# New turn strings for four engines, and VectorE's attention chains on the link semaphore

## The diff under test

Some digits of the four turn strings change places; each string keeps its length and its count of each digit. VectorE's attention code drops the semaphores top_ready, slot_step and fin_step. Where it waited on them for its own last instruction, it now calls the stream's Link, which raises and awaits one semaphore that counts on through all stages. One wait, on top_ready ahead of null_d, falls away.

```diff
--- before.py
+++ after.py
@@ -88,22 +88,22 @@
 
 TURNS = {
     "vector": (
-        "004003333333330333303121000200021000331000201001111111111011010011100010010001100000000001101111111111111111"
+        "004003333333330333303121002000021000331000201001111111111011010011100010010001100000000001101111111111111111"
         "100000010011100000010001000100101110011101110101100001101001000110000111101001000111000110101111001001100100"
-        "110001110001100000010101101011101110011111110011101111110001100010000110001000100101001001111010010110111101"
+        "110001110001100000010101101011101110011111110011101111110001100010000110001000100101001001111011000110111101"
         "111111111"),
     "scalar": (
-        "002222020220200000100000130300031011131101111111011131010000013133111111000000000000000000100111011111110111"
+        "002222020220200000100000130300031011131101111111011113010000013133111111000000000000000000100111011111110111"
         "111101101001000010000000100001101110111011111010111000010000010000100001010011010001100101101111011100110000"
-        "111111111111110111100000000000000000000010010111111111110111111111101010000100000001000000101010001001110011"
+        "111111111111110111100000000000000000000001010111111111011111111111011010000100000001000000101010001001110011"
         "10010111101111111111111111"),
     "gpsimd": (
-        "001000212110000021221111100200002020022121211221111010100011100010000201020011100101001111111111000001111100"
+        "001000201211000021221111100200002020022121211221111010100011100010000201020011100101001111111111000001111100"
         "1000000001010111111111"),
     "tensor": (
         "000000000000120000000000001001000001000101110111111111111011111111111111101000010000000010010011100001010011"
-        "010001011000011100110001110111001111011011111011011001100100100100000001000000000100000101001011111101011111"
-        "011111010111000100101011110100000000100000100000100000100100011100010111110110000100011000001011111101111011"
+        "010001011000011100110001110111001111011011111011011001100100100100000000000100000101001000001011111101011111"
+        "011110110111000100101011110100000000100000100000100000100100011100010111110010001100011000001101111101111011"
         "111110111001100001111111001111100111100100110001000101001011010001100110010101111001011101110011111011111101"
         "101010010100100000100000000000100100000100000010010000111000100111111101001101011000100101111011111111111111"
         "11111111111111111"),
@@ -467,8 +467,8 @@
 
 
 ATTN_SEMS = ("proj_psum proj_copied rotary_step qkv_ready hi_staged lo_staged slots_clear stage_ready null_prod null_score "
-             "kq_psum kq_copied s1_full s1_read top_ready slot_step slots_ready max_psum q2_ready s2_full s2_biased p_raw "
-             "from_pool pv_done o_copied ob_psum null_in for_pool fin_step rows_biased att_ready aT_psum aT_ready out_psum")
+             "kq_psum kq_copied s1_full s1_read slots_ready max_psum q2_ready s2_full s2_biased p_raw "
+             "from_pool pv_done o_copied ob_psum null_in for_pool rows_biased att_ready aT_psum aT_ready out_psum")
 HALF_HEADS = H // 2
 
 
@@ -755,7 +755,7 @@
             v.tensor_tensor(at[:, T:HC], at[:, T:HC], f.bias_k(h, P), ALU.add).then_inc(s.from_pool, 1)
 
 
-def attn_dve(nc, dve, s, g, f, n, b):
+def attn_dve(nc, dve, s, g, f, link, n, b):
     w, v = s.attn, nc.vector
 
     def maxima(h):
@@ -776,10 +776,8 @@
             if half == 0:
                 dve.wait_ge(s.null_score, 1)
             nulls = w.null_s[:, :].rearrange("p (t h) -> p t h", h=H)[:, :, here]
-            v.tensor_tensor(w.top[:, :, here], w.top[:, :, here], nulls, ALU.max).then_inc(s.top_ready, 1)
-            dve.wait_ge(s.top_ready, half + 1)
-        v.tensor_scalar(at[:, :, :, KQ:KQ + 1], top, -1.0, None, ALU.mult).then_inc(s.slot_step, 1)
-        dve.wait_ge(s.slot_step, 2 * b + half + 1)
+            link(v.tensor_tensor(w.top[:, :, here], w.top[:, :, here], nulls, ALU.max))
+        link(v.tensor_scalar(at[:, :, :, KQ:KQ + 1], top, -1.0, None, ALU.mult))
         v.scalar_tensor_tensor(out=at[:, :, :, KQ + 1:KQ + 2], in0=top, scalar=-1.0, in1=at[:, :, :, KQ:KQ + 1].bitcast(fp32),
                                op0=ALU.mult, op1=ALU.subtract).then_inc(s.slots_ready, 1)
 
@@ -824,7 +822,6 @@
             place_maxima(h // HALF_HEADS)
     if f.null:
         yield
-        dve.wait_ge(s.top_ready, 2)
         v.tensor_tensor(w.null_d[:, :], w.null_s[:, :], w.top[:, :, :].rearrange("p t h -> p (t h)"), ALU.subtract).then_inc(s.null_in, 1)
     else:
         for h in range(H):
@@ -843,11 +840,9 @@
     num, den = sums[:, :, :, 0:HD], sums[:, :, :, HD]
     if f.null:
         v.tensor_tensor(w.num[:, :, :, :], num, w.nulls[:, :, :, :], ALU.add)
-        v.tensor_tensor(w.den[:, :, :], den, w.null_p[:, :].rearrange("p (t h) -> p t h", h=H), ALU.add).then_inc(s.fin_step, 1)
-        dve.wait_ge(s.fin_step, 1)
+        link(v.tensor_tensor(w.den[:, :, :], den, w.null_p[:, :].rearrange("p (t h) -> p t h", h=H), ALU.add))
         num, den = w.num[:, :, :, :], w.den[:, :, :]
-    v.reciprocal(w.rden[:, :, :], den).then_inc(s.fin_step, 1)
-    dve.wait_ge(s.fin_step, 2 if f.null else 3)
+    link(v.reciprocal(w.rden[:, :, :], den))
     v.tensor_tensor(heads(w.att[:, :, :]), num, w.rden[:, :, :].unsqueeze(3).broadcast_to([P, ST, H, HD]), ALU.mult).then_inc(s.att_ready, 1)
     yield
     dve.wait_ge(s.out_psum, b + 1)
@@ -1120,7 +1115,7 @@
             links = [Link(dve, s.link) for s in streams]
             before = {"attn0": (load_attn, FOR_ATTN), "ffn1": (load_later, LATER)}
             in_turn("vector", [of_stream(s, dve, lambda s, f, n, c: ffn_dve(nc, dve, s, g, f, links[s.number], n, c),
-                               lambda s, f, n, b: attn_dve(nc, dve, s, g, f, n, b), before) for s in streams]
+                               lambda s, f, n, b: attn_dve(nc, dve, s, g, f, links[s.number], n, b), before) for s in streams]
                     + [prepare(), split_lo(dve, v, f0), constants()])
 
         @block.scalar

```

## The program it belongs to

```python
x = x + 0.5 * _L0_ffn_ref(_layernorm(x), gate_w, w_up, w_down, expert_bias)
x = x + _L0_attn_ref(_layernorm(x), wq_sem, wk_sem, wq_geo, wk_geo, wv, wo, k_sem_null, k_geo_null, v_null)
x = x + 0.5 * _L0_ffn_ref(_layernorm(x), ...)
x = x + 0.5 * _L1_ffn_ref(_layernorm(x), W_gate, W1, b1, W2, b2)
x = x + _L1_attn_ref(_layernorm(x), qkv_w, qkv_b, proj_w, proj_b, rel_pos_emb)
x = x + 0.5 * _L1_ffn_ref(_layernorm(x), ...)
# layer 0 ffn, for each expert e:
w_t = jnp.sum(jnp.where(sel == e, top_scores, 0.0), axis=-1)
h = jnp.square(jax.nn.relu((xf * w_t[:, None]) @ wu.T))
acc = acc + h @ wd.T
```

## Where the time went without the edit

| | |
|---|---|
| time, median of 3 runs | 298.96 us (298.48 to 299.33) |
| the profiled execution: span of the slowest core (core 1) | 297.8 us (cores 295.5 to 297.8) |
| median span of the dies | 296.2 and 296.7 us, granted clock 0.850 and 0.859 |
| TensorE busy | 262.1 us, 88% |
| VectorE busy | 216.9 us, 73% |
| ScalarE busy | 195.3 us, 66% |
| GpSimd busy | 146.4 us, 49% |
| chain that ended last | PE 64%, DVE 10%, ACT 6%, SPq 6%, issue 4%, POOL 4%, DMA 4% |

### One profiled run, no edit

The page is one execution under the profiler, slowest core; times in us unless marked ns, Lnnn a source line. Parts: engine busy times, 40 slices in busy tenths (PEclk is TensorE's granted clock), DMA queues, the critical chain, the costliest instruction groups (busy, mean ns, idle before and its releaser), DMA issues.

```text
span 297.8 us, 5928 instructions; the slowest of 8 cores (295.5 to 297.8 us)
## 1 busy us (share of the span) xinstructions
PE 262.1 (88%) x1992; PEld 225.5 (76%) x1992; DVE 216.9 (73%) x776; ACT 195.3 (66%) x397; POOL 146.4 (49%) x189
## 2 busy tenths in 40 slices
PE   2399698878899879989999999978989599999995
PEld 1399588557566669789999999937556388999995
DVE  3799776589734467788878778967986549888672
ACT  2586798675574459588758768418658637689572
POOL 2033087831899406043657996333314406556752
PEclk9999779675555599999999999977556759999998
DMA  7889980000000000000599960000000000000000
GB/s 150 192 168 196 339 142 15 1 1 2 0 3 0 0 2 1 2 0 1 85 136 137 136 77 3 0 0 2 2 0 2 1 0 2 1 2 1 2 19 20
DMA packets 15711, 13.75 MB, mean 46 GB/s; under 512 B 1904, under 2 KB 13632, under 8 KB 15680
## 3 DMA queue, kind: packets, MB, share of 16 engines
q1 hardware_dynamic: 15680, 13.36, 25.6%
HBM read 12.04 MB, written 1.31 MB: 45 GB/s over the span
## 4 chain that ended last, share of the span: by engine, by line
PE 64%; DVE 10%; ACT 6%; SPq 6%; issue 4%; POOL 4%; DMA 4%; DVEq 0%; ACTq 0%; POOLq 0%
PE s_banks L232 7%; PE s_banks L262 6%; PE s_banks L534 6%; PE s_banks L234 6%; PE s_banks L233 6%; PE s_banks L256 6%; PE s_banks L257 6%; DMA ffn_down_raw<-in_down 4%; PE s_banks L590 3%; PE s_banks L541 3%; DVE s_junk L765 2%; PE s_banks L242 2%; SPq L1010 2%; PE s_banks L552 2%; PE s_banks L562 2%
## 5 line engine op out<-in xcount | busy, mean ns | idle before, releaser
L363 POOL TENSOR_TENSOR s_h_lo<-s_h,s_h_hi 128x512 fp32r<-128x512 f32 x56 | 75.5, 1357 | 79.5 <-ACT s_h L345 76.1
L340 ACT ACTIVATE s_h_hi<-s_scaled 128x512 fp32r<-128x512 f32 x96 | 59.7, 630 | 20.4 <-DVE s_scaled L391 12.7
L391 DVE SCALAR_TENSOR_TENSOR s_scaled<-s_banks,b,s_wb 128x256 f32<-128x256 f32 x128 | 54.1, 476 | 11.9 <-PE s_banks L234 11.1
L232 PE MATMUL s_banks<-s_x_hi,ffn_up_hi 128*128 128x256 f32 x192 | 58.6, 305 | 4.7 <-DVE ffn_up_lo L1025 4.1
L233 PE MATMUL s_banks<-s_x_lo,ffn_up_hi 128*128 128x256 f32 x192 | 56.0, 292 | 0.0
L234 PE MATMUL s_banks<-s_x_hi,ffn_up_lo 128*128 128x256 f32 x192 | 56.0, 291 | 0.0
L256 PE MATMUL s_banks<-s_h_hi,ffn_down_hi 128*128 128x256 f32 x192 | 50.6, 287 | 0.0
L257 PE MATMUL s_banks<-s_h_hi,ffn_down_lo 128*128 128x256 f32 x192 | 49.4, 281 | 0.0
L345 ACT ACTIVATE s_h<-s_scaled 128x512 f32<-128x512 f32 x76 | 47.2, 622 | 0.0
L232 PEld LDWEIGHTS s_banks<-s_x_hi,ffn_up_hi 128*128 128x128 f32 x192 | 38.6, 201 | 6.8 <-issue 4.9
L262 PE MATMUL s_banks<-s_h_lo,ffn_down_hi 128*128 128x256 f32 x192 | 39.0, 286 | 3.0 <-DVE s_h_lo L401 2.9
(11 more groups left out here) (162 smaller groups left out, 518.3 us busy)
## 6 DMA issues: line engine op xcount, KB each, us to landing
ffn_up_raw<-in_up SPq DMA_DIRECT2D x4, 512.0 KB, 12.0
ffn_down_raw<-in_down SPq DMA_DIRECT2D x4, 512.0 KB, 12.3
table_k<-curves_dram SPq DMA_DIRECT2D x16, 128.0 KB, 6.9
table_q<-curves_dram SPq DMA_DIRECT2D x16, 128.0 KB, 9.8
ffn_up_raw<-in_up SPq DMA_DIRECT2D x4, 256.0 KB, 7.2
ffn_down_raw<-in_down SPq DMA_DIRECT2D x4, 256.0 KB, 8.2
curves_dram<-s_curves SPq DMA_DIRECT2D x4, 256.0 KB, 14.5
wqkv<-in_wqkv SPq DMA_DIRECT2D x2, 192.0 KB, 3.5
```

What stands on the lines that cost most here:

```text
L232: mm(u, f.up_hi[:, k, :], m.x_hi[:, :], start=True, stop=False)
L340: nc.scalar.activation(m.h_hi[:, j % NH, :], m.scaled[:, j % NS, :], rounded).then_inc(s.hi_full, 1)
L363: nc.gpsimd.tensor_tensor(m.h_lo[:, j % NH, :], m.h[:, j % NH, :], m.h_hi[:, j % NH, :].bitcast(fp32), ALU.subtract).then_inc(s.lo_pool, 1)
L391: i = v.scalar_tensor_tensor(out=m.scaled[:, j % NS, k * T:(k + 1) * T], in0=s.ps[:, j % NU, k * T:(k + 1) * T], scalar=f.b1[:, 2 * j + k: ...
```

## A guess before measuring

The prediction saw no single limit: TensorE nearly fills the second ffn0 and following ffn1 stages, elsewhere waiting on VectorE and ScalarE. Link 0.0, TensorE's exchange +0.8 and other exchanges -0.5 made +0.3 us: 299.3 us, range 297.3 to 301.2.

## Timing with the edit

The edit cost 1.2% of the run time.

| | before | after |
|---|---|---|
| time, median of 4 runs | 299.14 us (298.48 to 299.80) | 302.70 us (300.87 to 303.95) |
| ratio, 95% interval | | 1.0115 (1.0069 to 1.0161) |
| profiled execution, spans of the eight cores | 295.5 to 297.8 us, mean 296.6 | 295.1 to 300.1 us, mean 297.8 |

What follows compares the result with a forecast made beforehand.

Steps and rivals of the forecast that it cites:

- The other exchanges ... I take -0.5 us for them together: VectorE and GpSimd near 20 us, ScalarE near 35 us and ending the second attention, VectorE's order ends: -0.5 us, estimated.
- The sum is +0.8 us: Second ffn0 stage, TensorE: four turns run afterwards 1.57, idle time saved 0.46, earlier last up projection 0.3 us.
- a full granted clock behind the stage: ffn1 stage behind the second ffn0: TensorE works 62.08 of 63 us at full granted clock; exchanged turns move little.
- The link semaphore, counted as 0.0 us: VectorE's attention waits: no computing instruction removed, replaced waits remain, only one already satisfied wait disappears; 0.0 us.
- The strongest slower way, 300.6 us: Stand before L281 paid in full, nothing won elsewhere, no idle time in the following ffn1 stage: +1.6 us.

## Review

### Why the prediction was wrong

The prediction was 299.3 us, no change that matters, within 297.3 to 301.2 us. The kernel took 302.7 us against 299.14 us, ratio 1.0115 (1.0069 to 1.0161).

**The main cause of the measured outcome** is an exchange in GpSimd's order. The turn that clears the first stream's attention slots, and waits for the bias curves to reach DRAM ahead of that, was put ahead of three turns that make the low half of h for the second stream's first ffn0 stage. GpSimd then stood 5.1 us on the slowest core for the transfer, TensorE 2.5 us for GpSimd, and the stage ended 11.05 us behind the landing on seven of eight cores. With GpSimd's new order alone in the kernel before it took 304.43 us, ratio 1.0162 (1.0126 to 1.0198), which is clear of noise and more than the whole change cost. With GpSimd's order of before put back in the changed kernel it took 301.15 us (ratio 1.0072), 1.55 of the 3.6 us less. With the curves stored earlier, and the changed order kept, the stretch from the first stream's end of that stage to the second's took 16.5 us instead of 17.7 us, as with the old order (16.4 us), though behind a stand of 11 us for a weight tile.

The rest of the loss went when turns of TensorE and ScalarE were put back as well: to 300.74 us with TensorE's in the second ffn0 stage, and to 299.99 us (ratio 1.0001, 0.9932 to 1.0071) with ScalarE's in the second attention besides. That makes steps of 1.55, 0.4 and 0.75 us, taken in this one order and each not much larger than the scatter of the runs, so the shares within the whole change are rough.

**"The other exchanges ... I take -0.5 us for them together": this is the step that failed.** I put GpSimd's exchange near 20 us and priced it with others at a gain, without asking what each moved turn waits for. The turn itself is three memsets of 0.15 to 0.31 us. Its cost is the wait in front: the exchange moved a wait for a transfer that was still landing at 41 to 45 us to a place in the queue reached at 39.4 us on the slowest core. Before, the memsets ran at 47.36 us on core 1, just behind the landing at 46.8 us, and GpSimd stood for nothing on any core. It can be read in the kernel's text and in the trace of before; both were at hand.

**"The sum is +0.8 us" for the stand at L281** was right. This is the exchange that puts TensorE's transposes of the second stream's expert weights ahead of four turns of the first stream's down projection in the second ffn0 stage, before their input is ready. TensorE was predicted to stand up to 1.7 us and stood 1.58 us, and the stage grew from 15.45 to 16.39 us on seven of eight cores, +0.94 us; on the eighth it took 18.72 us, at a lower granted clock. With TensorE's old turns put back it was 15.45 us again on all eight. What I did not see is what follows. I read a full granted clock behind the stage from one core; on four of the eight cores of before the clock fell there and the stretch took 20.1 us, on the other four and on all eight of the changed kernel 18.6 us. In the mean of these two executions that makes up for 0.75 of the 0.94 us. That the stand brings this about is not shown: the clock fell there on four of eight cores too when the changed kernel stored its curves earlier. Putting TensorE's turns back gained only 0.4 us of the time (301.15 against 300.74 us), but 1.2 us of the mean core (297.2 against 296.0 us over four and six executions), so that the loss predicted in detail was there in the mean and hardly in the slowest core.

**The same -0.5 us also covered ScalarE's turns at the end of the second attention,** and missed there too. With ScalarE's turns of the second attention put back, on top of GpSimd's and TensorE's, the attention stretch went from 55.9 to 54.45 us in the mean. Over 32 cores with the new turns and 32 with the old the difference is 1.0 us, of which 0.3 to 0.7 us are left between cores whose clock stayed low. The other parts of the same term, the early exchanges of VectorE and ScalarE and VectorE's last, were not priced by any run; all of them were still in the kernel whose ratio was 1.0001.

**The link semaphore, counted as 0.0 us,** was right: alone it gave a ratio of 1.0000 (0.9982 to 1.0019).

**The strongest slower way, 300.6 us,** named the stand at L281. The direction came true mainly by another way, and further. The range was too narrow for a reason of its own: I reckoned with the rows of one core, but the time is that of the slowest of eight. In the profiled executions the mean span grew by 1.3 us and the slowest by 2.3 us; over all executions the mean core grew by 1.8 us and the slowest by 3.3 us. Once a stage's end hangs on a landing that differs by 3.4 us between cores, the slowest core can take the latest of them, as core 2 did in the profiled execution. The parts don't add up either: GpSimd's string alone cost 5.0 us, more than the whole change.

### What to carry to other kernels

Price an exchange in a fixed order by what each moved turn waits for, not by its work. A turn of 0.2 us that waits for a transfer is as long as the transfer is late, and everything behind it in the queue pays, so compare the instant at which the queue reaches it with the landing in the trace of before, on every core. Where several cores run the same program and the slowest counts, reckon a new dependence on a transfer with its latest landing, not its mean one. And when transfers are reordered to free one, look at what the next in line was feeding: here the kernel took 313.65 us instead of 302.70 us.

### What the runs showed of the hardware

**A transfer's landing depends on what was issued ahead of it.** The four stores of the curves (256 KB each) landed in a median of 15.0 us behind 4 MB of weight loads from the same engine's queue, and in 8.3 us ahead of them, each on core 2. The Trainium skill, "DMA: Bandwidth & Descriptors", section "Queues, rings and completion order", has each DMA engine consume its descriptors in the ring's order. The two figures agree with that.

**VectorE stood for GpSimd within a single instruction.** In the kernel after on core 2 a 128x128 tensor_scalar of VectorE took 0.93 us and its twin behind it 0.21 us:

```profile
24.75 0.93 DVE L1091 TENSOR_SCALAR wqkv<-wqkv 128x128 f32<-128x128 f32 x1
25.59 0.21 DVE L1092 TENSOR_SCALAR wqkv<-wqkv 128x128 f32<-128x128 f32 x1
```

GpSimd's subtraction ran from 24.29 to 25.59 us beside it:

```profile
24.29 1.30 POOL L363 TENSOR_TENSOR s_h_lo<-s_h,s_h_hi 128x512 fp32r<-128x512 f32 x1 [2.59 <-ACT s_h L345]
```

The long one ends 0.09 us behind GpSimd's. In the kernel before, on core 2, the same instruction came when GpSimd's subtraction was as good as done, and took 0.20 us:

```profile
24.32 0.20 DVE L1096 TENSOR_SCALAR wqkv<-wqkv 128x128 f32<-128x128 f32 x1
22.95 1.40 POOL L363 TENSOR_TENSOR s_h_lo<-s_h,s_h_hi 128x512 fp32r<-128x512 f32 x1 [0.85 <-ACT s_h L345]
```

It took 0.91 to 0.93 us on all 40 cores of the five profiled kernels with the new turns of VectorE, and ended 0.08 to 0.09 us behind GpSimd's each time; it took 0.20 to 0.22 us on all 24 cores of the three with the old ones. The Trainium skill, "SBUF — State Buffer", section "Who interferes with whom", describes contention of these two engines as an exclusive lock on a shared pair of ports, held for the whole of the instruction that was issued first. GpSimd's began first here, and the length and the end of VectorE's agree with that. It is an effect of 0.7 us; what such waits add up to was not measured.

**The granted clock makes a stage's length jump.** Core 5 from 122 to 134 us in the kernel before (first fence) and after (second), clock in the third column from the end:

```profile
122.00:128.00 6.00, 4.93 (x35) 4.31 (x34) 5.03 (x17) 4.70 (x10) 2.54 (x3) 0.91 0.01 3
128.00:134.00 6.00, 6.00 (x44) 6.00 (x44) 4.37 (x13) 3.82 (x9) 1.66 (x2) 0.80 0.00 0
```

```profile
122.00:128.00 6.00, 4.70 (x35) 3.88 (x34) 4.10 (x12) 3.62 (x8) 1.95 (x3) 1.00 0.01 3
128.00:134.00 6.00, 6.00 (x52) 6.00 (x53) 5.76 (x20) 5.57 (x12) 2.18 (x3) 1.00 0.00 0
```

The same stretch took 20.09 us at 0.91 and 0.80, and 18.58 us at 1.00. Of the two levels, 0.50 is 1.2 GHz and 1.00 is 2.4 GHz; 0.91 and 0.80 are means of stretches that had both. From 122 to 128 us TensorE was busy for 4.93 us where the clock fell and for 4.70 us where it stayed full. The clock fell there on 4 of 8 cores of before and on none of the 16 cores of the changed kernel and of the one with GpSimd's string back, which both have the stand at L281. But it fell on 4 of 8 cores of a run of the changed kernel with the curves stored ahead of the weights' loads, which has the stand too, so the stand doesn't prevent it. The first attention, from the second stream's end of ffn0 to the first stream's end of attention, likewise took 38.6 to 41.6 us, by the stretch of it at full clock (core 0 of after: 1.00 from 86 to 92 us, 38.56 us; core 1: 0.50, 41.31 us). Here, differences of 1 to 2 us between single cores say nothing of an exchange until such steps are sorted out.
